# Perceiver block on one core: the second stage's heads and tails in fp32r and three slots instead of bf16 and six, masked attention begun with no barrier, and the second batch's features made during it

## The chip, the cores and the metric

The kernel runs on one core of one Trainium2 chip. The metric is the device time of a launch in microseconds (us). The engines are TensorE (PE in the profile, with PEld for its weight loads), VectorE (DVE), ScalarE (ACT), GpSimd (POOL) and SyncE (SP), which here only issues DMAs. PEclk in a row is the granted TensorE clock as a share of full speed.

## The reference

Two batches of 256 rows of width 256 (`x`) and 4096 context rows of width 128 (`ctx`) go through three blocks, 16 heads of width 16 each time:

```python
x = x + xattn(_layernorm(x), ctx, ctx)          # 256 queries x 4096 keys
x = x + attn(_layernorm(x))                     # local window + random features
x = x + ffn(_layernorm(x))                      # GQA attention, then 8 experts, top 2
```

The middle one is the one that the change is mostly about. With a window of 128 keys and M = 24 features:

```python
q_prime = exp(q_logs - max_over_features) + EPS     # log_feat = x @ proj - |x|^2 / 2, scaled
k_prime = exp(k_logs - max_over_keys_and_features) + EPS
g_scores = q_prime @ k_prime.T * SCALE + mask
global_qk = where(g_scores <= 0, 0, g_scores)
l_scores = q @ k.T * SCALE + mask
local_score = softmax(l_scores - log_norm) - global_qk * g_prime_scale
out = local_score @ v + global_out * g_prime_scale
```

The block after it has plain attention (16 query heads, 4 key heads, no mask), which the kernel runs with the same code and `masked=False`.

## The kernel before

All work is laid out by hand: each engine has its own list in a block, and semaphores order them. A Block ends with a barrier for all engines.

**Stage 1, cross attention.** There are 8 groups `g` of 4 heads of a batch, and a group's keys lie in `stack`, a buffer with the rows of three "slots" for each head (the fp32r head h, again h, and the tail l), so that one fp32r matmul yields a product of nearly fp32 precision. SP copies keys from `kparts` into the slots by DMA. The first group's (lines 431 to 438) come in 4 chunks of 1024 keys, 48 DMAs, and the second's (`load_slots`, line 369) in 2 halves, 24 DMAs; a DMA of the first waits until ACT and DVE have made that chunk's h and l. A unit of the score maxima is one matmul of 512 keys (line 753), which DVE reduces, two at a time at first (line 647), later one at a time (line 641). The scores proper (line 771) need the maxima of the whole group and the turned queries `QTx` (copied by ACT, line 596). Small jobs (`aux_of(k)`) are sprinkled over the periods `k` by the tables `V0_PERIODS`, `K1_PERIODS`, `K_PERIODS` and `V_PERIODS`: turning and projecting context rows to keys (line 807, then ACT line 592 and POOL lines 500 and 501) or values (line 812). Periods under 0 are the prologue, in which only maxima of the first group are made.

**The lead of the masked stage** is a Block of its own: stage 1's output projection and residual, layer norm, the qkv projection (line 1145, R = 0 to 3 are the four tiles of 128 rows, two for each batch), the turned q and k (`xT`, line 1156), the features' logarithms (line 1164, 128x192 a matmul), squares on ACT and DVE, the key maxima over a batch through two small transposes, and then `features_high` (ACT lines 971 and 973), `features_lower` (DVE lines 980 to 984) and copies (ACT line 992, POOL line 1000). In it q and k are split for the scores as bf16 parts, in six slots of 16 (`QSLOT = "hmhmlh"`), by `high_act` (four ACT operations a tile, lines 937 to 940), `lower_dve` (six DVE operations) and `middle_pool`.

**Masked attention** (`attention(masked=True)`, from line 1190) runs in turns `i`. Turn i makes the query-side scores of group i (`scores_q`, lines 1319 for the mask and 1324), the key-side scores and exps of group g = i - 1 (`scores_k`, lines 1338 and 1343, ACT line 1465), its features' products (lines 1358 and 1359, two bf16 matmuls a head since they use six slots too; DVE line 1531 multiplies them with the window `wmask`), and the weighted sums (line 1374). The operands are turned on PE (lines 1290 and 1292, 128x128 each, 8 for one kind of one group) into the two PSUM banks 0 and 1, in the order of `uses`, and copied out by ACT (line 1455) or DVE (line 1457); a turn into a bank waits until the last but one was copied:

```python
                        n = use_no[kind, g]
                        if n >= 2:
                            pe.wait_ge(*read(n - 2))
```

The maxima of `scores_q` (DVE line 1521) go as two more rows into q before it is turned as `QT`. The features' turned operands FQ, FK, FKL of group i are made in turn i, one turn before `features(g, ...)` uses them.

**The middle block** (residual, layer norm, q/k/v of the third stage, with the same `high_act`, `lower_dve` and `middle_pool` for each R) stands between barriers, then follow the unmasked attention and the experts' part, which the change leaves alone.

Of the kernel before, what the change touches and what calls it, by code (L numbers as in the profile page):

```python
# [15 lines left out]
P = 128  # L16
# [16 lines left out]
QSLOT = "hmhmlh"  # L33
KSLOT = "hhmmhl"
NS = len(QSLOT)
SROWS = NS * DH
MROWS = SROWS + 3

# [64 lines left out]
def build(nc, t_in, out):  # L103
# [4 lines left out]
    with ExitStack() as ctx:  # L108
# [55 lines left out]
        V2 = sb("V2", [P, RT, H * VW + 32 - VW], over="kpt", off=4 * 6144)  # L164
# [50 lines left out]
        s_slots0 = [sem(f"s_first_slots{c}") for c in range(4)]  # L215
# [57 lines left out]
        QN = view(bigw, 0, [P, RT, H, P], BF16)  # L273
        KN = view(bigw, 4096, [P, RT, H, P], BF16)
        FQ = view(bigw, 8192, [P, RT, H, P], BF16)
        FK = view(bigw, 12288, [P, RT, H, P], BF16)
        wqkvT = view(ctxw, 512, [P, KT, 3 * D])
        projb = view(ctxw, 0, [P, 8 * M])
        w1 = view(ctxw, 0, [P, E, KT, FF])
        w2 = view(bigw, 8192, [P, E, FF // P, D])  # L280
        QK = view(kw_, 0, [P, RT, 2 * D])
        fq = view(kw_, 2048, [P, RT, H, M])
        fk = view(kw_, 3584, [P, RT, H, M])
        FKL = view(kw_, 5120, [P, RT, H, M], BF16)
# [3 lines left out]
        xT = view(vgw, 0, [P, 2, KT, B * L])  # L288
        xsq = view(vgw, 2048, [P, RT, 2 * D])
        KSg = view(vgw, 0, [P, 2, 2 * GH * P], BF16)  # L290
        FQT = view(vgw, 1024, [P, 2, 2 * GH * P], BF16)
        FKT = view(vgw, 2048, [P, 2, 2 * GH * P], BF16)
        FKLT = view(vgw, 3072, [P, 2, 2 * GH * P], BF16)
# [32 lines left out]
        s_squares = sem("s_squares")  # L326
        s_logs = sem("s_logs")
        s_logs_q = sem("s_logs_q")
        s_logs_done = sem("s_logs_done")
        s_feat_exp = sem("s_feat_exp")  # L330
        s_kmax_rows = sem("s_kmax_rows")
        s_kmaxT = sem("s_kmaxT")
        s_kmax_reduced = sem("s_kmax_reduced")
        s_qk_lower = sem("s_qk_lower")
        s_qk_high = sem("s_qk_high")
        s_v_read = sem("s_v_read")
        s_feat_high = sem("s_feat_high")
        s_feat_lower = sem("s_feat_lower")
        s_feat_all = sem("s_feat_all")
# [31 lines left out]

        def wait_loaded(eng, g, half):

            if g == 0:
                for c in (2 * half, 2 * half + 1):
# [29 lines left out]
        with nc.Block() as block:  # L405
            @block.sync
            def _(sp):
# [20 lines left out]
                for c in range(4):  # L428

                    ks = slice(1024 * c, 1024 * c + 1024)  # L430
                    for part, made in (("h", s_k_high), ("l", s_k_parts)):
                        sp.wait_ge(made, 2 * c + 2)
                        for j in range(GH):
                            for n in range(len(KSL)):
                                if KSL[n] == part:
                                    sp.dma_start(stack[slot_rows(j, n), 0, j % 2, ks].bitcast(F32),
                                                 kparts[part][DH * j:DH * j + DH, ks]).then_inc(s_slots0[c], 16)
# [35 lines left out]
            def _(pool):  # L473
# [33 lines left out]
                pool.memset(projb, 0.0).then_inc(s_proj_zero, 1)  # L507

# [18 lines left out]
                pool.tensor_copy(identh[:, :], identf[:, :])  # L527
                for par in range(2):
                    wait_loaded(pool, NG - 2 + par, 1)
# [4 lines left out]
                pool.memset(QN[:, :, :, SROWS:P], 0.0)  # L534
                pool.memset(KN[:, :, :, SROWS:P], 1.0)
# [8 lines left out]
            def _(act):  # L544
# [23 lines left out]

                act.activation(rec[:, 0, 0:1], ve[:, 0:1], ACT.Exp)
# [101 lines left out]
            def _(pe):  # L671
# [159 lines left out]
                for k in range(-LEAD, KEND + 3):  # L831
                    units = units_of(k)
                    for kind, i in aux_of(k) if k < 0 else ():
                        small_job(kind, i)
# [1332 lines left out]
```

## Time and profile before

| what | value |
| --- | --- |
| median of 3 runs | 792.96 us (792.76 to 793.33) |
| profiled execution | 792.75 us, span 790.0 us |
| PE / DVE / ACT / POOL busy in the span | 87% / 68% / 61% / 13% |
| stage 1 ends, lead's first work | 466.8 us |
| masked attention's second turn begins | 525.56 us |
| masked attention ends | 610.5 us |
| unmasked attention begins, ends | 643.0 us, 690.5 us |

The span is that of the profile's records; 2.75 us of the execution lie outside it. A row of a timeline has the start in us, the length in us, the engine, the line, the operation and its tiles, xN where N alike follow one another, and in brackets the idle time ahead of it with what ended it. Matmuls are pipelined, so that N matmuls of a row take less than N times the mean of one: the row's length over N is what one costs in a stream.

### The profile page before, as it was taken

The numbers are of one execution on the slowest core, as the hardware profiler recorded it, in microseconds if no ns is written. First come the engines' busy times: TensorE is split into PE (matmuls) and PEld (weight loads), VectorE is DVE, ScalarE is ACT, GpSimd is POOL, SyncE is SP. The second block draws the span as 40 slices with busy tenths as digits, with TensorE's granted clock in tenths as the row PEclk, the third lists the DMA queues.
The fourth block names the chain that finished last, engine by engine and source line by source line (L and its number), as shares of the span: only waits on it lengthen the run. The fifth ranks groups of instructions, "written<-read, shape, count | busy, mean of one in ns | idle before, by whom it ended". The sixth has DMA issues, their size and how long they took to land. (4 is left out here: it accounts for less than half of the span.)

```text
span 790.0 us, 15517 instructions
## 1 busy us (share of the span) xinstructions
PE 684.5 (87%) x6228; PEld 426.2 (54%) x6228; DVE 541.0 (68%) x1048; ACT 481.1 (61%) x654; POOL 98.9 (13%) x167
## 2 busy tenths in 40 slices
PE   5895999999999999999999987279998548859995
PEld 4552455655555555556555555246665435448883
DVE  5696798877788777888886018967765667654223
ACT  3521587777777777777778976367665246541322
POOL 1203400012210032100005201300000020030000
PEclk9987799999999999999999999689999779977998
DMA  8669155335533562365430000060000032000000
GB/s 300 113 99 141 38 76 66 55 48 81 70 42 51 81 81 34 50 81 81 66 78 1 2 2 1 0 227 2 2 2 1 1 128 87 1 15 1 1 1 27
DMA packets 24254, 44.06 MB, mean 56 GB/s; under 512 B 9016, under 2 KB 17464, under 8 KB 21492
## 3 DMA queue, kind: packets, MB, share of 16 engines
q1 hardware_dynamic: 23352, 42.56, 30.2%
q8 instruction: 49, 0.80, 0.4%
q10 hardware_dynamic: 832, 0.53, 0.2%
q14 instruction: 21, 0.17, 0.1%
HBM read 17.13 MB, written 0.52 MB: 22 GB/s over the span
## 5 line engine op out<-in xcount | busy, mean ns | idle before, releaser
L641 DVE TENSOR_REDUCE mx<-ps 128x1 f32<-128x512 f32 x448 | 282.7, 686 | 61.6 <-PE ps L753 60.9
L577 ACT ACTIVATE PT<-ps 128x1024 f32<-128x1024 f32 x256 | 259.9, 1025 | 58.8 <-PE ps L771 58.0
L787 PE MATMUL ps<-PT,Vg 128*32 128x256 f32 x2048 | 160.7, 392 | 0.9 <-issue 0.7
L753 PE MATMUL ps<-stack,QSx 48*128 48x512 f32 x512 | 140.5, 507 | 6.1 <-DVE mx L647 2.9
L771 PE MATMUL ps<-QTx,stack 50*128 50x256 f32 x1024 | 116.0, 289 | 4.8 <-ACT QTx L596 2.5
L771 PEld LDWEIGHTS ps<-QTx,stack 50*128 50x128 f32 x1024 | 104.8, 189 | 21.5 <-ACT PT L577 8.3
L753 PEld LDWEIGHTS ps<-stack,QSx 48*128 48x128 f32 x512 | 55.9, 188 | 106.7 <-DVE mx L641 51.8
L787 PEld LDWEIGHTS ps<-PT,Vg 128*32 128x32 f32 x2048 | 42.3, 108 | 36.7 <-ACT PT L577 2.5
L1292 PE MATMUL ps<-identb,big 128*128 128x128 bf16 x464 | 36.6, 229 | 25.3 <-PEq L1009 14.3
L1521 DVE TENSOR_REDUCE Qg<-ps 128x2 f32<-128x512 f32 x64 | 41.3, 685 | 16.9 <-PE ps L1324 16.4
L1465 ACT ACTIVATE PT<-ps 128x1024 f32<-128x1024 f32 x32 | 32.8, 1026 | 24.8 <-PE ps L1343 24.8
L1292 PEld LDWEIGHTS ps<-identb,big 128*128 128x128 bf16 x464 | 30.7, 103 | 30.2 <-issue 25.6
L647 DVE TENSOR_REDUCE mx<-ps 128x2 f32<-128x1024 f32 x32 | 37.4, 1220 | 11.1 <-PE ps L753 11.1
L1455 ACT ACTIVATE Vg<-ps 128x1024 bf16<-128x1024 bf16 (+2 forms) x40 | 35.5, 892 | 13.6 <-PE ps L1292 11.6
L500 POOL CAST kpt<-kr 128x512 fp32r<-128x512 f32 x24 | 14.7, 611 | 197.6 <-ACT kr L592 154.5
L812 PEld LDWEIGHTS ps<-wv,ctxT 128*128 128x128 f32 x256 | 31.0, 191 | 12.0 <-DVE mx L641 9.9
L812 PE MATMUL ps<-wv,ctxT 128*128 128x128 f32 x256 | 37.1, 288 | 0.0
L592 ACT ACTIVATE kr<-ps,bkc 128x512 f32<-128x512 f32 x24 | 16.5, 688 | 32.9 <-PE ps L807 19.3
L608 ACT ACTIVATE Vg<-ps 128x256 f32<-128x256 f32 x64 | 21.1, 383 | 23.2 <-PE ps L812 23.2
L807 PE MATMUL ps<-ctxT,wk 128*128 128x512 f32 x48 | 31.0, 731 | 4.9 <-ACT kr L592 4.9
L501 POOL TENSOR_TENSOR kpt<-kr,kpt 128x512 f32<-128x512 f32 x24 | 30.7, 1277 | 1.9
L663 DVE RECIPROCAL rec<-ps 128x8 f32<-128x8 f32 x8 | 1.6, 203 | 35.6 <-PE ps L819 35.6
(284 smaller groups left out, 871.6 us busy)
## 6 DMA issues: line engine op xcount, KB each, us to landing
stack<-kpt SPq DMA_DIRECT2D x168, 128.0 KB, 4.6
ctxn<-in_ctx_dram SPq DMA_DIRECT2D x8, 512.0 KB, 9.9
ctxT<-in_L_ffn_w_dram SPq DMA_DIRECT2D x8, 512.0 KB, 7.6
big<-in_L_ffn_w_dram SPq DMA_DIRECT2D x8, 512.0 KB, 7.4
stack<-kpt SPq DMA_DIRECT2D x48, 64.0 KB, 2.4
kpt<-in_L_attn_Wqkv_w_dram SPq DMA_DIRECT2D x1, 768.0 KB, 4.9
X<-in_x_dram SPq DMA_DIRECT2D x1, 512.0 KB, 4.6
out_dram<-X SPq DMA_DIRECT2D x2, 256.0 KB, 2.1
```

What stands on the lines that cost most here:

```text
L577: act.activation(PTs[s % 4], ST[s % 2], ACT.Exp, scale=SCALE).then_inc(s_probs, 1)
L641: dve.tensor_reduce(mx[:, g % 2, u % 8, u // 8:u // 8 + 1], max_bank(n), AX.X, ALU.max).then_inc(s_max_reduced, 1)
L647: dve.tensor_reduce(mx[:, 0, u % 8 - 1:u % 8 + 1, u // 8], ps[:, at:at + 2, :], AX.X, ALU.max).then_inc(s_max_reduced, 2)
L753: pe.matmul(max_bank(n), QSx[t, g % 2, r // 2, :], stack[t, g % 2, r // 4, 512 * c:512 * c + 512], start=True, stop=True).then_inc(s_max_s ...
L771: return pe.matmul(ST[s % 2][:, tile, 256 * jj:256 * jj + 256], stack[rows, g % 2, jj, P * t:P * t + P], QTx[rows, g % 2, 2 * jj:2 * jj + ...
L787: mm = pe.matmul(ACC[32 * j:32 * j + 32, 0:L], Vg[:, g % 2, v0:v0 + 32], PTs[s % 4][:, L * j:L * j + L], start=(t == 0), stop=(t == SPG - 1))
L807: mm = pe.matmul(o, wk[:, P * half:P * half + P], ctxT[:, b, at:at + 512], start=True, stop=True)
L812: mm = pe.matmul(o[:, P * q:P * q + P], ctxT[:, b, P * t:P * t + P], wv[:, P * half:P * half + P], start=True, stop=True)
L1292: mm = pe.transpose(o[:, P * r:P * r + P], src[kind][:, 2 * b + q, h, :], identb[:, :])
L1455: eng.activation(o, i_, ACT.Copy).then_inc(ts["a_td_act"], 1)
L1465: act.activation(PTn[:, k, :], ps[:, 4:6, :], ACT.Exp, scale=SCALE).then_inc(ts["a_exp"], 1)
L1521: dve.tensor_reduce(nmall[:, 2 * b + q, at:at + 2], bank_of(u), AX.X, ALU.max, negate=True).then_inc(ts["a_sr"], 1)
```

## The change

- **Stage 1.** The first group's slots come in three chunks (keys 0 to 1023, 1024 to 2047, 2048 to 4095), 36 DMAs; four of them (the tails of the first chunk) are issued from ACT's queue. The tables move values later and key jobs: four of group 1's key jobs instead of two now stand in periods from 0 on. In periods under 0, a period has its maxima units right behind the small jobs, and at period 0 the scores come ahead of the units. ACT's table load for Exp moves from before the loop into the prologue. POOL makes the window and a constant `halfb` near the stage's end.
- **Lead.** Its Block, and so its barrier, is gone: its work goes into the block of the masked attention, in an order of its own (`lead_act`, `lead_pool`, DVE's and PE's lists). q and k are split into fp32r head and fp32r tail in three slots of 16 in 64 columns. The squares are added by a second matmul (`x2T` with `halfb`) into the same PSUM bank. Only batch 0's features are made ahead of the turns; batch 1's are made by DVE, ACT and POOL in turns 1 to 4.
- **Turns.** Two heads lie in one 128-row operand, at partitions 0 and 64 (QN, KN: `h:h + 2`), so that a kind takes 4 transposes in fp32 for a group. Scores are fp32r matmuls of 52 rows (48 in the unmasked stage, 50 on its key side); the mask is written only where the window can reach. Features are one fp32r matmul of 72 rows a head. Their operands FQ0, FQ1, FK0, FK1 (two heads each, 72x512) are turned and copied in the same turn that uses them. The w1 DMAs now wait for the last logarithms.
- **Middle block and unmasked attention** use the same split and pairs.

```diff
-V0_PERIODS = (-17, -16, -15, -14, -13, -12, -11, -10)
-K1_PERIODS = (-8, -7, -6, -5, -3, -2, 1, 3)
-K_PERIODS = (-4, -3, 0, 1, 4, 6, 8, 10)
-V_PERIODS = (19, 21, 23, 25, 26, 35, 39, 44)
+V0_PERIODS = (-17, -16, -15, -14, -13, -11, -9, -7)
+K1_PERIODS = (-6, -5, -4, -3, 0, 1, 3, 5)
+K_PERIODS = (-4, -4, 0, 0, 4, 4, 9, 9)
+V_PERIODS = (21, 21, 25, 25, 30, 30, 39, 39)
...
+        FIRST_KEYS = ((0, 1024), (1024, 2048), (2048, NK))
...
+                first_slots(sp, 0, "h")
+                for c in range(1, 3):
+                    first_slots(sp, c, "h")
+                    first_slots(sp, c, "l")
...
-            act.activation(slots_of(QN, R, H, 0), q_, ACT.Copy)
-            act.activation(slots_of(KN, R, nk, 0), k_, ACT.Copy).then_inc(s_qk_high, 1)
-            act.activation(slots_of(QN, R, H, 2, 3), both(q_, H), ACT.Copy)
-            act.activation(slots_of(KN, R, nk, 1, 3), both(k_, nk), ACT.Copy)
+            act.activation(slot(QN, R, 0).bitcast(F32R), q_, ACT.Copy)
+            kk = k_.unsqueeze(2).broadcast_to([P, nk, 2, DH])
...
-            link_dve(dve.tensor_tensor(rk, k_, slots_of(KN, R, nk, 0), ALU.subtract))
-            dve.tensor_copy(slots_of(QN, R, H, 3), rq)
-            link_dve(dve.tensor_copy(slots_of(KN, R, nk, 3), rk))
-            dve.tensor_tensor(slots_of(QN, R, H, 4), rq, slots_of(QN, R, H, 3), ALU.subtract)
-            link_dve(dve.tensor_tensor(slots_of(KN, R, nk, 5), rk, slots_of(KN, R, nk, 3), ALU.subtract))
-            dve.sem_inc(s_qk_lower, 1)
+            dve.tensor_tensor(slot(QN, R, 1), q_, slot(QN, R, 0), ALU.subtract)
...
+                    pe.matmul(o, xT[:, side, k, at], projb, start=True, stop=False)
+                    mm = pe.matmul(o, x2T[:, side, k, at], halfb, start=False, stop=True)
...
+                if masked and has_g:
+                    out += [("FQ0", g, "act"), ("FQ1", g, "act"), ("FK0", g, "act")]
+                if masked and has_o:
+                    out += [("O", o, "dve")]
+                if masked and has_g:
+                    out += [("FK1", g, "act")]
...
+                        for p in range(2):
+                            for a in range(2):
+                                rows = slice(HW * a, HW * a + qrows)
+                                at = L * p if masked else 0
+                                mm = pe.matmul(banks[a][:, p], QSx[rows, g % 2, 2 * p + q, :], KC[rows, g % KBUF, at:at + L],
+                                               start=not masked, stop=True, skip_group_check=True)
...
+                        for j in (2 * a, 2 * a + 1):
+                            mm = pe.matmul(o[:, L * (j % 2) + from_q(k):L * (j % 2) + L], FKT[0:3 * M, j, P * k:P * k + P],
+                                           FQT[0:3 * M, j, from_q(k):L], start=True, stop=True)
```

PE's list in one masked turn before, in the middle of the stage, reads as follows (the part from the first scores of group i to the features of group g; `kr,identh` is the mask, `identb,big` a transposition):

```order
L1319 MATMUL ps<-kr,identh 128x512
L1324 MATMUL ps<-Vg,QS 128x256 x2
L1338 MATMUL ps<-kr,identh 128x512
L1343 MATMUL ps<-QT,Vg 128x256 x2
L1338 MATMUL ps<-kr,identh 128x512
L1343 MATMUL ps<-QT,Vg 128x256 x2
L1302 MATMUL ps<-identf,OTs 128x128 x2
L1319 MATMUL ps<-kr,identh 128x512
L1324 MATMUL ps<-Vg,QS 128x256 x2
L1292 MATMUL ps<-identb,big 128x128 x8
```

And PE's list at the same place of a turn after (from the second scores of group i on; line 1298 turns features, 1317 the sums):

```order
L1337 MATMUL ps<-kr,identh 128x512 x2
L1343 MATMUL ps<-KSx,QSx 128x256 x4
L1298 MATMUL ps<-identf,big 72x128 x4
L1360 MATMUL ps<-kr,identh 128x512 x2
L1367 MATMUL ps<-QTx,KSx 128x256 x4
L1298 MATMUL ps<-identf,big 72x128 x4
L1317 MATMUL ps<-identf,OTs 128x128 x2
L1298 MATMUL ps<-identf,big 72x128 x4
L1360 MATMUL ps<-kr,identh 128x2x128 x2
L1367 MATMUL ps<-QTx,KSx 128x256 x4
L1379 MATMUL ps<-FQT,FKT 128x256 x2
```

Three of the four turns of features now stand among the scores (FQ1, FK0, FK1), and their first product (line 1379) follows them in the same turn; before, the products used what the turn before had turned.

ACT's list in one masked turn before and, in the second fence, after (1465 and 1528 are the exps, 1455 and 1518 the copies of turned operands, 1471, 1487, 1534 and 1551 the copies of sums):

```order
L1487 ACTIVATE PT<-ps 128x256
L1465 ACTIVATE PT<-ps 128x1024
L1455 ACTIVATE Vg<-ps 128x1024
L1465 ACTIVATE PT<-ps 128x1024
L1455 ACTIVATE Vg<-ps 128x1024 x2
L1455 ACTIVATE Vg<-ps 24x1024
L1471 ACTIVATE OTs<-ps 128x256
```

```order
L1518 ACTIVATE FQT<-ps 72x512
L1551 ACTIVATE PT<-ps 128x256
L1518 ACTIVATE FQT<-ps 72x512
L1528 ACTIVATE PT<-ps 128x1024
L1518 ACTIVATE FKT<-ps 72x512 x2
L1528 ACTIVATE PT<-ps 128x1024
L1518 ACTIVATE KSx<-ps 128x512
L1534 ACTIVATE OTs<-ps 128x256
```

The copies of FK0 and FK1 moved to a place between the two exps, behind the first.

PE's list after, where the lead now runs into the attention (line 1119 is qkv, 1131 turns q and k, 1282 turns the split q and k, 1306 and 1308 are the key maximum's two):

```order
L1282 MATMUL ps<-identf,big 128x128 x8
L1119 MATMUL ps<-ctxT,lnT 128x512 x2
L1119 MATMUL ps<-ctxT,lnT 128x256 x2
L1337 MATMUL ps<-kr,identh 128x2x128 x2
L1343 MATMUL ps<-KSx,QSx 128x256 x4
L1306 MATMUL ps<-identf,Qg 16x128
L1131 MATMUL ps<-identf,kpt 128x128 x8
L1308 MATMUL ps<-Qg,onesf 128x16
L1337 MATMUL ps<-kr,identh 128x512 x2
L1343 MATMUL ps<-KSx,QSx 128x256 x4
```

Before, nothing of the attention stood ahead of the lead's last matmul and its barrier; now group 0's scores stand ahead of the logarithms of batch 1.

## Rows read from the trace of the kernel before

**Rows 1.** Windows by stage: length, busy us and count of PE, PEld, DVE, ACT, POOL; PEclk, DMA share, GB/s.

```profile
79.80:91.40 11.60, 11.58 (x54) 5.78 (x58) 7.61 (x13) 4.80 (x6) 3.06 (x4) 0.53 0.19 39
...
466.80:514.70 47.90, 27.14 (x132) 19.48 (x133) 37.94 (x89) 25.22 (x48) 9.96 (x14) 0.85 0.00 1
514.70:525.50 10.80, 8.01 (x68) 5.22 (x68) 6.12 (x12) 7.40 (x9) 0.00 (x0) 0.71 0.89 314
525.50:610.50 85.00, 79.32 (x924) 54.14 (x924) 58.62 (x139) 52.65 (x64) 0.96 (x2) 1.00 0.04 14
610.50:643.00 32.50, 13.71 (x64) 11.15 (x64) 22.84 (x73) 12.55 (x30) 4.88 (x9) 0.80 0.00 1
643.00:690.50 47.50, 39.80 (x406) 25.21 (x406) 33.23 (x86) 29.27 (x40) 0.00 (x0) 0.88 0.28 90
```

**Rows 2.** Timeline of SP's DMA issues in stage 1.

```profile
17.08 31.21 SPq L436 DMA_DIRECT2D stack<-kpt  x48
...
49.63 24.54 SPq L369 DMA_DIRECT2D stack<-kpt  x24
```

**Rows 3.** Waits of POOL in the same stretch: total us, times, longest.

```profile
POOL kpt L500 <- DMA stack<-kpt: 43.2, 2, 38.8
```

**Rows 4.** Timelines of PE, DVE and ACT where the prologue of stage 1 ends.

```profile
69.76 2.07 PE L807 MATMUL ps<-ctxT,wk 128*128 128x512 f32 x2 [4.90 <-ACT kr L592]
...
43.99 13.67 DVE L647 TENSOR_REDUCE mx<-ps 128x2 f32<-128x1024 f32 x12 [0.29 <-PE ps L753]
...
73.70 3.49 DVE L647 TENSOR_REDUCE mx<-ps 128x2 f32<-128x1024 f32 x3 [6.00 <-PE ps L753]
...
79.07 0.60 ACT L596 ACTIVATE QTx<-ps 128x512 fp32r<-128x512 f32 x1 [3.35 <-PE ps L816]
```

**Rows 5.** Timeline of PE in the lead of the masked stage.

```profile
475.72 5.43 PE L1145 MATMUL ps<-ctxT,lnT 128*128 128x512 f32 x16 [0.69 <-ACT lnT L909]
...
489.42 1.94 PE L1156 MATMUL ps<-identf,kpt 128*128 128x128 f32 x16 [1.72 <-DVE V L1063]
492.37 4.14 PE L1164 MATMUL ps<-ctxT,Vg 128*128 128x192 f32 x24 [1.02 <-ACT Vg L1043]
...
514.73 1.87 PE L1292 MATMUL ps<-identb,big 128*128 128x128 bf16 x16 [14.29 <-PEq L1009]
```

**Rows 6.** Timeline of PE: the first scores of masked turns 1, 4 and 5.

```profile
525.56 0.38 PE L1319 MATMUL ps<-kr,identh 128*128 128x512 f16 x1 [0.66 <-ACT Vg L1455]
...
526.00 0.38 PE L1319 MATMUL ps<-kr,identh 128*128 128x512 f16 x1
...
558.77 0.39 PE L1319 MATMUL ps<-kr,identh 128*128 128x512 f16 x1
...
569.44 0.39 PE L1319 MATMUL ps<-kr,identh 128*128 128x512 f16 x1
```

**Rows 7.** Groups by form in the masked turns: count, busy us, mean ns, idle ahead.

```profile
L1455 ACT ACTIVATE Vg<-ps 128x1024 bf16<-128x1024 bf16 x20 | 20.5, 1024 | 8.8 <-PE ps L1292 8.0
L1292 PE MATMUL ps<-identb,big 128*128 128x128 bf16 x272 | 19.8, 219 | 0.0
...
L1465 ACT ACTIVATE PT<-ps 128x1024 f32<-128x1024 f32 x16 | 16.4, 1025 | 11.2 <-PE ps L1343 11.2
...
L1531 DVE TENSOR_TENSOR kpt<-ps,kr 128x512 f32<-128x512 f32 x16 | 11.0, 687 | 5.0 <-PE ps L1359 4.8
```

**Rows 8.** Timeline of PE: eight fp32r scores of stage 1 in a stream.

```profile
449.56 0.90 PE L771 MATMUL ps<-QTx,stack 50*128 50x256 f32 x8
```

**Rows 9.** Timeline of POOL and DVE in the middle block.

```profile
631.73 2.36 POOL L1690 TENSOR_TENSOR lnx<-lnx,biases 128x1024 f32<-128x1024 f32 x1 [104.08 <-PE ps L902]
...
632.76 1.62 DVE L950 TENSOR_TENSOR att<-kpt,big 128x256 f32<-128x256 f32 x1 [0.89 <-ACT big L938]
```

**Rows 10.** Timeline of PE: the start of two unmasked turns.

```profile
660.38 0.62 PE L1292 MATMUL ps<-identb,big 128*128 128x128 bf16 x8
...
665.50 0.62 PE L1292 MATMUL ps<-identb,big 128*128 128x128 bf16 x8
```

More of the change, by code:

```diff
@@ new lines, in lower_dve, with again_pool, features_of @@
+            for c in range(2 if gqa else 1):
+                o = KN[:, R, c:2 * GH:2, :] if gqa else KN[:, R]
+                ins = dve.tensor_tensor(o[:, :, 2 * DH:3 * DH], k_, o[:, :, 0:DH], ALU.subtract)
+            ins.then_inc(s_qk_lower, 1)
+        def again_pool(pool, R, n):
+            pool.wait_ge(s_qk_high, n)
+            pool.tensor_copy(slot(QN, R, 2), slot(QN, R, 0)).then_inc(s_qk_again, 1)
+        F_SIDES = (1, 0)
+        def features_of(b, side):
+            if side == 0:
+                return fk[b], FK[b], 2 * M, M
+            return fq[b], FQ[:, RH[b]], M, 2 * M
@@ L1383, in _ @@
+                    for i in range(1 if masked else 0, NG + 2):
                         g, o = i - 1, i - 2
@@ L1417, in _ @@
-                        if masked and has_i:
-                            rows_T("FQ", i)
-                        if not masked and i + 1 < NG:
+                            continue
+                        if has_i:
+                            scores_q(i, 0)
+                        if has_g:
+                            rows_T("QT", g)
+                            features_T("FQ0", g)
+                        if has_o:
+                            sums(o, 0, 1)
+                            sums(o, 1, 1)
@@ new lines, in _ @@
+                        if has_i:
+                            scores_q(i, 1)
+                        if has_g:
+                            features_T("FQ1", g)
+                            scores_k(g, 0)
+                            features_T("FK0", g)
+                        if has_o:
+                            sums_T("O", o)
+                        if has_g:
+                            features_T("FK1", g)
+                            scores_k(g, 1)
+                            features(g, 0, 0)
@@ new lines, in less_max_k @@
+                    def less_max_k(b):
+                        n = use_no["KB", b]
+                        dve.wait_ge(*after("a_t", n + 1))
+                        dve.tensor_copy(kls[:, b, :], bank(n)[:, 0:H]).then_inc(ts["a_td_dve"], 1)
+                        dve.wait_ge(*read(n))
+                        for q in range(2):
+                            ins = dve.tensor_tensor(fk[b][:, q], fk[b][:, q], kls[:, b, :].unsqueeze(2).broadcast_to([P, H, M]),
+                                                    ALU.subtract)
+                        ins.then_inc(s_less_k, 1)
@@ L1551, in _ @@
+                    for i in range(1 if masked else 0, NG + 2):
                         g, o = i - 1, i - 2
@@ L1583, in _ @@
                             outputs("OG", o)
+                        if masked and i == 1:
+                            key_maxima_dve(dve, 1)
                         if masked and has_g:
```

825 lines of the change are left out of this document (435 added, 390 removed).

## The prediction

> **What bounds the kernel now.** I read the windows by stage first, since the change touches stages with different limits. In masked attention PE is busy 79.3 of 85.0 us at full clock and nothing else comes near [rows 1], so it looks bound by PE. The lead has 27.1 us of PE in 47.9, then an idle PE of 14.3 us at the barrier while features are made, and the next 10.8 us still carry features work [rows 1, 5]. The middle block has 13.7 us of PE in 32.5, so its length is DVE's and ACT's chain, and the unmasked stage has 39.8 of 47.5 [rows 1]. In stage 1 only the seam between prologue and steady state is touched. There SP issues 48 small DMAs in 31.2 us, then 24 larger ones in 24.5, up to 74.2 [rows 2]; POOL waits 38.8 us for a slot DMA [rows 3]; the maxima of the first group stop for 6.0 us behind that and the scores' queries are copied only at 79.07 [rows 4].
>
> All sums are against the profiled execution, 792.75 us; it is 0.2 under the median of the runs, and I leave that difference out. A difference under 0.2% (1.6 us) can't be told from no change.
>
> **Stage 1: -4.** An SP issue costs 0.65 for 64 KB and 1.02 for 128 KB [rows 2]. After, SP issues 20 small ones and 12 large ones, 13.0 + 12.2 = 25.2 instead of 31.2, so group 1's slots come 5 to 6 us earlier, and so does POOL's next key job, and the 6.0 us hole in DVE's chain closes. It doesn't give all of that. DVE has eleven pairs of maxima behind 57.66 (43.99 + 13.67), at 1.16 each (3.49 for three): it can't end before 70.4, and ended at 77.2 [rows 4]; with the hand-over the queries come at 73 to 74 instead of 79.1, -5.5. Against it, two more key jobs (two matmuls each, about 1.1 a job at full clock, half of the 2.07 which the half clock took [rows 4]) fall in the stretch that PE bounds: +2.1. ACT's four DMA issues, 0.65 each, delay the prologue by at most 2.6 and the table load that leaves this place gives back as much. The granted clock is 0.53 in the 11.6 us after the seam, with PE busy throughout [rows 1]; a smoother prologue can shorten that by some us. I take -4, with +2 (the issues cost, the jobs cost, no hole closed) and -9 (clock back too) as bounds.
>
> **Lead: -17.9.** I compare the time of the first scores of turn 1, 525.56 before [rows 6]. After, PE has from 475.72 on: qkv 2 x 5.43 = 10.86, 16 turns 1.94 (0.12 each), logarithms 64 x 0.165 = 10.6 (32 matmuls of 128x192 more or less double the 24 in 4.14 [rows 5], as fp32 takes two records each), the split q and k of groups 0 and 1 (16 turns, 1.9), group 0's scores 1.5, the two small ones 0.3. That is 27.1; with the waits for layer norm's copies that stand already (0.7), one for DVE's split of batch 0 ahead of group 0's scores and the key maximum (about 3.2, from a walk through DVE's list), and the last copy of K (0.8), I come to 507.6. So the 14.3 us of idle PE go [rows 5], and features of batch 0 (ACT and DVE) are made under the logarithms of batch 1. Its cover is PE's 5.3 us of them; if that cover falls short, the first turns wait, which is where I put the rest: turn 1 at 13.9 and turn 2 at 13.4 (DVE has key maxima, and less-maximum work of 1.15 a tile in them), turn 3 at 11.9, with batch 1's ACT and DVE work.
>
> **Masked turns: +9.1 and +1.7.** A turn now takes 10.67 (558.77 to 569.44, [rows 6]). PE's work in a turn falls a little: 48 bf16 turns of 0.055 to 0.08 (272 of them in this window [rows 7], 16 in 1.87 at the lower clock of the lead [rows 5], 0.62 for eight alone [rows 10]) become 28 fp32 ones of 0.12 [rows 5]; scores of 256 columns cost 0.11 before and after (between 525.56 and 526.00 stand one mask, 0.22, and two scores, 0.44 in all [rows 6]; fp32r takes 0.90 for eight [rows 8]); a quarter of the mask's columns go (0.4); features halve their matmuls (-1.3 a turn). The sum is 9.2 instead of 9.6. But the turn gets a new chain. From the first scores of group i on, in PE's order:
>
> PE up to the first key-side scores: 12 scores 1.3, masks 0.9, QT, FQ0 and FQ1 12 turns 1.4, the sums of group o 0.8, together 4.5. A hand-over 0.2, exps 1.02 [rows 7], ACT's copy of FK0 0.6 (512 columns, as the QTx copy [rows 4]): 1.8. Behind it the second wait: a turn into a bank waits for the copy of the last but one; the order is FK0, O, FK1, so FK1 waits for FK0's copy. Its four turns 0.45, hand-over 0.2, copy 0.6, hand-over 0.2, the first product 0.25 and 0.2: 1.9. Then DVE's tail: products 0.69 and 0.69 [rows 7], two short ones of about 0.45 (between half and the whole of it), the sums' copy 0.36 and the copy of Q 0.65, less what overlaps, 3.2; the next scores wait for that. Sum 11.4, that is +0.75 a turn. Before, FK's copies had a turn of slack. Turns 1 to 7 take 13.9 + 13.4 + 11.9 + 4 x 11.4 = 84.8 instead of 525.56 to about 601.4, 75.9, +9 (I carry 9.1), and turns 8 and 9, of which the chain's part stays and the overlap goes, about 10.7 instead of 9.0, +1.7.
>
> The price that no row shows is the product of 128 fp32r columns in k = 1: between 0.06 (half of a 256 one) and 0.24 (two plain fp32 ones of 128 columns at 0.12). Four a turn: 0.2 to 1.0; I take 0.06, being the same operation as rows 8 with half the columns. It lies beside DVE's tail, which hides up to some 0.5; the upper end would add 0.5 a turn, 4 in all. Likewise POOL's copies of 768 columns (no row; from 0.6 to the 2.36 of a 1024-column sum [rows 9]) lie beside batch 1's wait until turn 5.
>
> A page to weigh. The pairs of scores lie at partitions 0 and 64. In stage 1's rows the fp32r scores are in such rows too, and cost 0.11 in a plain stream [rows 8]. The Trainium skill, "TensorE: Matmul & The Clock Gate", Part 3 on packing small matmuls, says that matmuls on different row groups run at the same time. By it the 16 scores of a turn would take 0.9 instead of 1.8, and the turn's chain 0.65 less, some 5 us over the stage. The row's 0.90 for eight, on row groups that alternate likewise, shows no such gain.
>
> **Middle block: -3.7.** It is DVE's chain. DVE's six operations for a tile become two (a group of about 1.6 to 0.86), ACT's four become three, and POOL no longer waits for DVE. Four tiles, of which the last two stand on the end, and the first has the 1.62 us operation beside POOL's 2.36 [rows 9], which shrinks too: 0.75 x 4 + 0.7. Bounds -1.5 (only the last tile counts) and -5.
>
> **Unmasked attention: -4.6.** A turn takes 5.12 (660.38 to 665.50 [rows 10]), and its chain goes QT's turn, DVE's copy, scores, exps 1.02 and ACT's Q copy 1.02 [rows 7] (a copy of the same form). That copy becomes 0.6; QT's 8 turns of 0.62 [rows 10] become 4 of 0.12. That is 0.5 a turn; seven turns 3.5, 0.8 for the first, 0.3 behind the last.
>
> **Sum.** -4 -17.9 +9.1 +1.7 -3.7 -4.6 = -19.4; 792.75 - 19.4 = 773.4. The experts' part is unchanged.
>
> **The rivals.**
> A: no new chain, turns of 10.3 to 10.7. PE's sum allows 9.2, and if FK1's wait hides behind other turns (or pairs overlap) the turns stay at the old length. Then the stage's +9.1 and +1.7 shrink by 5 to 8 and I get 765 to 768. For it: PE's list has the FK turns ahead of other work, and my chain has nine hand-overs, each guessed at 0.2. Against: nothing else in ACT's list lets FK0 out before the first exps. Chance 0.22, of which 0.05 that pairs overlap (0.65 a turn for eight turns, 5 us).
> B: the forecast, 773.4. Chance 0.46.
> C: the lead gives less. If the features of batch 0 aren't ready by 507.6, or DVE's less-maximum work of batch 1 holds up turns 1 to 3 (5 more us), and the seam of stage 1 gives nothing: 779 to 785. For it: before, ACT and DVE needed 14 us for just two batches' halves behind the last logarithm [rows 5]; and POOL's copies now lie beside DVE's operations, of which one of 256 columns took 1.62 beside a POOL operation [rows 9], where 512 columns take 0.69 without one [rows 7]. Eight of DVE's feature operations of 0.96 to 1.15 held up by 0.6 each would be the 5 us. Chance 0.25. The Trainium skill, "SBUF — State Buffer", section on the two separate sides, says of this that DVE and GpSimd share a port pair that is held exclusively for a whole instruction; the 1.62 agrees.
> D: slower. The granted clock was 1.00 in the masked turns with PE busy 93%, but 0.71 in the 10.8 us ahead of them and 0.53 after the prologue [rows 1]. If PE, idle more often in a turn of 11.4, is granted half (1.2 instead of 2.4 GHz) in these turns, its 9.2 are 18.4, and a turn is 7 longer. It decides from three of the eight turns on (19.4 / 7 = 2.8); all eight give 829. Against: unmasked turns with 84% busy have 0.88. Chance 0.04, and 0.03 for about no change (two turns and a half), the seam and the lead falling short.
>
> **Numbers.** 0.22 at 765 to 768, 0.46 at 773, 0.25 at 779 to 785, 0.07 beyond. The range reaches over A and C to their ends, and a little past A's, since its turns and an earlier clock in stage 1 (-9 instead of -4) can come together: 762 to 785. The likeliest's own is 768 to 778. Faster 0.93, same 0.02, slower 0.05.
>
> **What the profile after would show.** The QTx copy of group 0 at 73 to 75 and no wait of some 5 us on DVE there; no wait of PE of over 3 us between 475 and 508, and the first scores of turn 1 at 503 or so (507.6 less stage 1's 4); turns from 4 on at 11.4 with PE's wait before FK1 put down to ACT, and DVE's Q copy as the last releaser of the next scores; unmasked turns of 4.6; scores in a stream of eight at 0.9. The prediction would be wrong if turns keep 10.7 (A), if PE waits for features in turns 1 and 2 for more than 5 us (C), or if PEclk falls below 0.9 in the masked stage (D).

## The result and the profile after

The changed kernel takes 784.85 us (median of 4, 781.77 to 788.51) against 792.86 us (792.49 to 793.33) on the same chip, a ratio of 0.9898 with a 95% interval of 0.9871 to 0.9924. It is faster, as forecast, but by 8.0 us and not by 19.4. Its executions spread over 6.7 us, those of before over 0.8. The profiled one is a long one (787.77 us, span 785.7; before the span is 790.0, so 4.3 less), and the table by stage below tells of that execution.

The windows by stage of the changed kernel's profile, columns as in [rows 1]:

```profile
459.50:504.70 45.20, 41.25 (x191) 32.19 (x191) 22.96 (x55) 24.07 (x47) 6.52 (x7) 0.85 0.01 2
504.70:606.00 101.30, 85.93 (x743) 53.79 (x743) 59.84 (x137) 47.16 (x74) 1.93 (x2) 0.97 0.12 45
606.00:634.80 28.80, 13.81 (x64) 11.21 (x64) 19.81 (x63) 10.69 (x26) 4.30 (x5) 0.82 0.00 0
634.80:686.50 51.70, 47.13 (x352) 28.13 (x352) 30.96 (x70) 27.29 (x41) 0.00 (x0) 0.77 0.26 82
686.50:785.70 99.20, 79.72 (x552) 68.19 (x552) 36.48 (x91) 28.44 (x67) 6.50 (x11) 0.87 0.03 9
```

and of before, cut at the same places of the program:

```profile
467.10:525.50 58.40, 35.15 (x200) 24.68 (x200) 44.06 (x101) 32.62 (x57) 9.93 (x14) 0.82 0.17 59
525.50:610.10 84.60, 79.32 (x924) 54.14 (x924) 58.26 (x138) 52.65 (x64) 0.96 (x2) 1.00 0.04 14
610.10:643.10 33.00, 13.72 (x65) 11.19 (x66) 23.20 (x75) 12.55 (x30) 4.88 (x9) 0.80 0.00 1
643.10:692.30 49.20, 40.84 (x416) 25.53 (x416) 33.23 (x87) 29.72 (x41) 0.00 (x0) 0.89 0.27 86
692.30:790.00 97.70, 78.22 (x552) 66.98 (x552) 36.52 (x91) 28.44 (x67) 6.51 (x11) 0.88 0.03 9
```

| part | forecast | measured in the two profiles |
| --- | --- | --- |
| stage 1, end 467.1 to 459.5 | -4 | -7.6 |
| lead, to the first scores of turn 1 | -17.9 | -13.2 |
| masked turns | +10.8 | +16.7 |
| middle block | -3.7 | -4.2 |
| unmasked attention | -4.6 | +2.5 |
| experts | 0 | +1.5 |
| sum | -19.4 | -4.3 |

The PEclk column is what the reader should see first: the granted clock fell in the unmasked stage from 0.89 to 0.77, and in the lead it is 0.85 though PE is busy 41.25 of 45.20 us there. The lead's idle PE of 14.3 us [rows 5] is gone. The rest is in the turns. PE's timeline of one masked turn of the changed kernel, from its first scores (546.03) to the next (558.33):

```profile
546.03 0.38 PE L1337 MATMUL ps<-kr,identh 128*128 128x256 f16 x2 [0.77 <-DVEq L1609]
...
550.54 0.51 PE L1367 MATMUL ps<-QTx,KSx 52*128 52x256 f32 x4
550.97 0.63 PE L1298 MATMUL ps<-identf,big 128*72 128x128 f32 x4
551.44 0.38 PE L1317 MATMUL ps<-identf,OTs 128*128 128x128 f32 x2
552.64 0.63 PE L1298 MATMUL ps<-identf,big 128*72 128x128 f32 x4 [0.82 <-ACT FKT L1518]
...
554.05 0.47 PE L1379 MATMUL ps<-FQT,FKT 72*128 72x256 f32 x2
...
558.33 0.38 PE L1337 MATMUL ps<-kr,identh 128*128 128x256 f16 x2 [0.77 <-DVEq L1609]
```

and ACT's and DVE's in the same turn:

```profile
551.08 1.02 ACT L1528 ACTIVATE PT<-ps 128x1024 f32<-128x1024 f32 x1 [0.28 <-PE ps L1367]
...
552.00 0.58 ACT L1518 ACTIVATE FKT<-ps 72x512 fp32r<-72x512 f32 x1
...
553.31 0.59 ACT L1518 ACTIVATE FKT<-ps 72x512 fp32r<-72x512 f32 x1 [0.72 <-PE ps L1298]
...
554.56 0.69 DVE L1604 TENSOR_TENSOR kpt<-ps,kr 128x512 f32<-128x512 f32 x1 [2.33 <-PE ps L1379]
```

This is the forecast's chain, row for row: PE to the key-side scores (550.97), exps, FK0's copy, PE's wait of 0.82 for it, FK1's turn and copy, the first product at 554.05, DVE's tail, a wait of 0.77 put down to DVE. It is 12.3 long, not 11.4; before, a turn was 10.67 [rows 6]. PE's own work in a turn didn't fall. The windows of one turn before and, in the second fence, after, have 10.40 and 10.59 us of it:

```profile
558.77:569.44 10.67, 10.40 (x126) 7.30 (x125) 7.48 (x18) 6.76 (x9) 0.00 (x0) 1.00 0.01 2
```

```profile
546.03:558.33 12.30, 10.59 (x97) 6.85 (x98) 7.91 (x18) 6.77 (x11) 0.83 (x1) 1.00 0.01 1
```

### The profile page after: what moved, and what is told of

Read it like the earlier page. It is cut to its first block and busy times, and to the rows that moved or that the text cites. A ratio compares the mean times of both kernels' runs of the same rounds, so it can differ in the third digit from the quotient of the medians.

```text
span 785.7 us, 14929 instructions
## 1 busy us (share of the span) xinstructions
PE 700.2 (89%) x5974; PEld 436.7 (56%) x5974; DVE 515.4 (66%) x974; ACT 462.7 (59%) x651; POOL 98.6 (13%) x167
## 5 line engine op out<-in xcount | busy, mean ns | idle before, releaser
L776 PE MATMUL ps<-stack,QSx 48*128 48x512 f32 x512 | 137.8, 508 | 5.3 <-DVE mx L670 3.8
L794 PE MATMUL ps<-QTx,stack 50*128 50x256 f32 x1024 | 113.5, 288 | 4.8 <-ACT QTx L619 2.5
L1528 ACT ACTIVATE PT<-ps 128x1024 f32<-128x1024 f32 x32 | 32.8, 1025 | 17.2 <-PE ps L1367 16.7
L835 PE MATMUL ps<-wv,ctxT 128*128 128x128 f32 x256 | 33.9, 283 | 0.9 <-ACT ctxT L610 0.9
L1282 PE MATMUL ps<-identf,big 128*128 128x128 f32 x176 | 30.2, 313 | 4.1 <-PEq L1734 3.6
L1604 DVE TENSOR_TENSOR kpt<-ps,kr 128x512 f32<-128x512 f32 (+1 forms) x32 | 17.7, 553 | 21.1 <-PE ps L1379 19.3
L1282 PEld LDWEIGHTS ps<-identf,big 128*128 128x128 f32 x176 | 22.2, 159 | 10.4 <-issue 4.2
```

The lines of the kernel that those rows point to most:

```text
L776: pe.matmul(max_bank(n), QSx[t, g % 2, r // 2, :], stack[t, g % 2, r // 4, 512 * c:512 * c + 512], start=True, stop=True).then_inc(s_max_s ...
L794: return pe.matmul(ST[s % 2][:, tile, 256 * jj:256 * jj + 256], stack[rows, g % 2, jj, P * t:P * t + P], QTx[rows, g % 2, 2 * jj:2 * jj + ...
L835: mm = pe.matmul(o[:, P * q:P * q + P], ctxT[:, b, P * t:P * t + P], wv[:, P * half:P * half + P], start=True, stop=True)
L1282: mm = pe.transpose(o[:, L * p + P * q:L * p + P * q + P], T[:, 2 * b + q, h:h + 2, :].rearrange("p h d -> p (h d)"), identf[:, :])
L1528: act.activation(PTn[:, k, :], ps[:, 4:6, :], ACT.Exp, scale=SCALE).then_inc(ts["a_exp"], 1)
```

## The experiments

Each run's stages are read from its own profile, of one execution; ratios are against the kernel before on the same chip, while the medians of different runs come from several chips. For stage 1 I use one more number, since the clock's half level there lasts for different times: the time from the copy of QTx of group 0 to the stage's end, less (120 - start) x (1 - PEclk of the window from the copy to 120), called "corrected" below. Before it is 382.3, after 377.9. PEclk has two decimals, so it is good to some 0.3.

**The slots of the first group**, `s_slots_old`: `first_slots` for four chunks, all from SP's queue.

```diff
-        FIRST_KEYS = ((0, 1024), (1024, 2048), (2048, NK))
+        FIRST_KEYS = tuple((1024 * c, 1024 * c + 1024) for c in range(4))
...
-                    if c == 2:
-                        first_slots(act, 0, "l")
```

> The changed kernel with the first group's slots issued as before (four chunks, 48 DMAs, all from SP's queue), its new tables of periods kept. If the 7.6 us by which stage 1 ends earlier (467.1 to 459.5) come from the shorter DMA queue, the queries' copy moves back from 75.9 to 79 or later and stage 1 ends at 463 to 467. If they come from the tables, stage 1 still ends near 460.

Median 784.57, ratio 0.9896 (0.9876 to 0.9917), so the time of the whole kernel doesn't change. The QTx copy is at 78.97 (75.89 with the new slots, 79.07 before), the stage ends at 461.8 and not at 463 to 467, corrected 378.3. The 3.1 us at the seam can't be put down to the DMA queue from this pair alone, because the copy moves with the granted clock. In ten profiles with the new slots and the new tables of the first two groups it comes anywhere from 71.64 (`b_og_late`) to 77.66 (`t_both`). The windows from 45 us to the copy, of `t_q_act`, `t_both`, `s_slots_old` and the kernel before, one in each fence, show it in their PEclk:

```profile
45.00:73.79 28.79, 21.22 (x83) 11.51 (x82) 26.64 (x26) 5.22 (x12) 7.36 (x8) 0.77 0.91 140
```

```profile
45.00:77.66 32.66, 26.45 (x82) 13.24 (x82) 26.67 (x26) 5.33 (x11) 7.50 (x8) 0.60 0.83 135
```

```profile
45.00:78.97 33.97, 26.21 (x82) 12.48 (x82) 25.97 (x26) 5.22 (x12) 7.33 (x8) 0.58 0.78 119
```

```profile
45.00:79.07 34.07, 23.77 (x82) 10.18 (x80) 25.96 (x26) 6.60 (x14) 7.43 (x9) 0.77 0.83 123
```

At 0.77 the copy comes at 73.79 with the change and at 79.07 before, which is 5.3 less; at 0.60 and 0.58 it comes at 77.66 and 78.97, which leaves 1.3 for the slots. How much of the 5.3 is the queue's stays open. In POOL's waits, the wait for a slot DMA (40.2 us) is back where the changed kernel has 31.4 at most, for ACT:

```profile
POOL kpt L503 <- DMA stack<-kpt: 40.2, 1, 40.2
```

**The tables.** `s_tables_old` takes all four tables as before, `s_kv_old` only `K_PERIODS` and `V_PERIODS`.

> The changed kernel with the old tables of periods, its new slot DMAs kept. By the forecast the tables cost about 2 us (two more key jobs in the stretch that PE bounds), so stage 1 would end at 457 to 458. By the rival, that the new tables let PE run through the prologue's end without a hole and so bring the full clock back sooner, it ends at 463 to 467.

> The changed kernel with only the tables of the later groups' key and value jobs (K_PERIODS, V_PERIODS) as before, the first two groups' tables new. Taken from the QTx copy of group 0 to the end of stage 1, less half of the stretch at half clock, the runs so far give 378.1 (new tables) and 381.2 to 381.9 (old ones). If the pairs of jobs in one period are what saves it, this gives 381 to 382; if it is the first two groups' tables, 378.

| | median, ratio | QTx copy | stage end | corrected |
| --- | --- | --- | --- | --- |
| before | | 79.07 | 467.1 | 382.3 |
| changed | 784.85, 0.9898 | 75.89 | 459.5 | 377.9 |
| all tables old | 783.40, 0.9889 (0.9849 to 0.9929) | 75.72 | 469.0 | 381.3 |
| later tables old | 788.73, 0.9940 (0.9912 to 0.9968) | 75.98 | 467.4 | 384.4 |

The end at 469.0, outside both ranges expected, is mostly clock: half the clock was granted from about 72 to 100 in that execution, and from 73 to 87 in the changed kernel's. Its median, 783.4, says nothing clear against 784.85. The corrected numbers pull the tables apart: with the later tables old, the first two groups' new tables cost 3.1 (384.4 - 381.3; I had +2.1 for two key jobs more), and the new later tables save 6.5 (384.4 - 377.9), for which I had nothing. The medians agree in direction only: the ratio with the later tables old is 0.9940 against 0.9898, and the two intervals just overlap.

What is saved is PE time. In the later tables two jobs share a period and stand side by side in PE's list. PE's timeline at a value job, with the row behind it, before:

```profile
243.94 1.16 PE L812 MATMUL ps<-wv,ctxT 128*128 128x128 f32 x8
245.03 0.50 PE L753 MATMUL ps<-stack,QSx 48*128 48x512 f32 x2
```

and two such jobs in the changed kernel:

```profile
202.95 2.05 PE L835 MATMUL ps<-wv,ctxT 128*128 128x128 f32 x16
204.93 0.50 PE L776 MATMUL ps<-stack,QSx 48*128 48x512 f32 x2
```

From start to start one job takes 1.09 us and two take 1.98, so a pair saves 0.20. Two key jobs do the same: 1.05 us alone (168.09 to 169.15, before) and 1.91 as a pair (165.28 to 167.19, after). The 12 pairs of value jobs and 8 of key jobs make about 4.0 of the 6.5 (an estimate from these rows); which work gives the rest I haven't isolated. With the later tables old PE's busy time in these jobs is that of before again (27.8 and 18.0 us between 120 and 450, against 24.6 and 15.9). That it is the change from one kind of matmul to another that is saved is my reading, and only argued.

**The chain of a turn.** `t_fk_early` turns FK0 ahead of the first key-side scores and copies it ahead of the exps:

```diff
                             features_T("FQ1", g)
+                            features_T("FK0", g)
                             scores_k(g, 0)
-                            features_T("FK0", g)
...
+                            copy_T(act, "FK0", g)
                             exps(g, 0)
-                            copy_T(act, "FK0", g)
```

> The changed kernel with FK0 turned ahead of the first key-side scores and copied ahead of the first exps. Theory: a masked turn of 12.3 us is a chain (PE up to those scores, exps, FK0's copy, FK1's turn and copy, first product, DVE's tail). The first exps then start 0.47 later, but FK1 needs no longer wait for FK0's copy behind them, and features begin some 0.5 earlier: turns of 11.8, the stage 4 us shorter. Rival: PE's own work (10.5 busy in 12.3) sets the turn, and nothing changes beyond 0.1.

`t_q_act` takes Q's copy from DVE's tail to ACT:

```diff
...
-                        if masked and i + 1 < NG:
-                            copy_T(dve, "Q", i + 1)
...
                         if masked and i + 1 < NG:
+                            copy_T(act, "Q", i + 1)
                             copy_T(act, "K", i + 1)
```

> The changed kernel with Q of group i + 1 copied by ACT ahead of K, not by DVE between the last two products, in turns 1 to 6. Theory (DVE's tail is the end of the chain, with a wait of 0.77 on PE before each turn's first scores): the tail loses 0.6, the turn takes 11.7 to 11.8, the stage 3 to 4 us less. Rival: PE's work bounds the turn, nothing changes; or ACT's two copies end as late as DVE's did, under 0.2 a turn.

`t_both` has both edits.

> The changed kernel with both earlier edits: FK0 turned and copied ahead of the first key-side scores and exps, and Q copied by ACT. Alone they gave turns of 11.65 and 11.7 instead of 12.3. If the chain theory holds and the two lie in different parts of the chain, their gains add until PE's own work (10.5 us) bounds: turns of 11.0 to 11.1, the stage some 9 us under the changed kernel's 101.3. Rival: each only moves the end to the same other wait, and together they give 11.6.

| | median | ratio, interval | turn | masked stage |
| --- | --- | --- | --- | --- |
| changed | 784.85 | 0.9898, 0.9871 to 0.9924 | 12.3 | 101.3 |
| FK0 early | 777.34 | 0.9800, 0.9766 to 0.9833 | 11.65 | 96.4 |
| Q by ACT | 777.88 | 0.9815, 0.9773 to 0.9858 | 11.7 | 96.9 |
| both | 772.24 | 0.9731, 0.9676 to 0.9786 | 11.05 | 90.9 |

The gains are a little larger than expected alone (0.65 and 0.6 a turn, against 0.5 and 0.5 to 0.6), and they add, as the chain says, down to where PE itself bounds. The waits of PE over two turns with both edits, at 552 to 574, are what the chain leaves:

```profile
PE ps L1360 <- ACT PT L1528: 0.6, 2, 0.3
PE ps L1337 <- DVEq L1611: 0.3, 2, 0.2
```

That is under 0.5 a turn, so PE's own work is some 10.6, as the window of the changed kernel's turn has it. It isn't the 9.2 of the forecast, hence even an ideal order of the new turn wouldn't beat the 10.67 of before by much.

**One step further in DVE's tail**, `b_og_late`: both edits, and the copy of the features' sums behind the second product.

> Both edits of the turns, and DVE copies the features' sums (0.36 us) behind the second product, not ahead of it. If DVE's tail is still on the chain, a turn of 11.05 loses up to 0.3; if PE's 10.5 and the hand-overs bound it, nothing changes.

The turn grew from 11.05 to 11.42 (median 771.28, 0.9742, 0.9718 to 0.9767, not distinct from `t_both`). A miss. Its row shows a wait that `t_both` doesn't have: K's turn waits for the bank that this copy frees. It is 0.27 of the 0.37.

```profile
559.14 0.66 PE L1282 MATMUL ps<-identf,big 128*128 128x128 f32 x4 [0.27 <-DVE kpt L1620]
```

**Do pairs on two row groups overlap?** `r_same_rows` exchanges the loops, so that successive scores use the same rows.

```diff
-                        for p in range(2):
-                            for a in range(2):
+                        for a in range(2):
+                            for p in range(2):
...
```

> The changed kernel with the two loops around the scores exchanged, so that successive matmuls of a group of four go to the same rows (0 to 63 twice, then 64 to 127 twice) and not to alternate ones. By the forecast's reading of the rows (0.107 a score, no overlap), nothing changes: unmasked turns of 4.88, masked 12.3. By the rule that matmuls on different row groups run side by side, the four cost up to twice as much now: unmasked turns, which PE bounds, grow by some 1.7.

Median 784.47, ratio 0.9869 (0.9799 to 0.9938); masked turns of 12.32, and in the unmasked stage at full clock a turn of 4.88 as before the exchange (its first scores of a turn at 655.57, 660.47, 665.35). The four take 0.51 in either order:

```profile
665.35 0.51 PE L1343 MATMUL ps<-KSx,QSx 48*128 48x256 f32 x4
```

So nothing overlaps here, and the forecast was right to go by its row [rows 8]. The Trainium skill, "TensorE: Matmul & The Clock Gate", Part 3 on packing small matmuls, says that matmuls on different row groups run at the same time; no row here agrees with it for matmuls of 48 to 52 rows and 256 columns.

**The clock in the lead.** In the changed kernel half the clock stands behind a wait of 2.36 us, PE's timeline:

```profile
489.50 0.28 PE L1306 MATMUL ps<-identf,Qg 128*16 128x128 f32 x1
492.14 1.09 PE L1131 MATMUL ps<-identf,kpt 128*128 128x128 f32 x8 [2.36 <-DVE kpt L1087]
```

and the window behind it:

```profile
492.10:499.90 7.80, 7.76 (x30) 6.50 (x31) 4.62 (x9) 5.04 (x9) 2.96 (x4) 0.57 0.01 2
```

`c_fill_lead` fills the wait:

```diff
                         key_max_T("KM", 0)
+                        pe.wait_ge(s_v_read, 3)
+                        for n in range(18):
+                            pe.transpose(ps[:, 7, 384:512], X[:, 0, 0:P], identf[:, :])
                         qk_T_pe(pe, 1)
```

> The changed kernel with 18 further transposes (about 2 us, into a bank nothing reads) where PE waits 2.4 us in the lead behind group 0's first scores; the half clock stood right behind that wait (492 to 499) in all profiles. If the idle PE brings it, the clock stays at 1 there and the lead is 2 to 3 us shorter, 41 to 42 instead of 44. If it comes anyway, the lead stays at 44.

The clock stays at full where it had fallen, and the lead is 41.6 long; PE's timeline and the lead's window:

```profile
487.52 2.13 PE L1433 MATMUL ps<-identf,X 128*128 128x128 f32 x18
490.05 1.09 PE L1131 MATMUL ps<-identf,kpt 128*128 128x128 f32 x8 [0.40 <-DVE kpt L1087]
```

```profile
458.50:500.10 41.60, 38.86 (x209) 30.35 (x210) 22.28 (x55) 23.86 (x47) 6.21 (x7) 0.96 0.01 3
```

Useless work of 2 us made the stretch 2.5 us shorter, against 44.1 in most other profiles. All 12 profiles of changed kernels that leave the wait unfilled have half the clock at its end or just behind it, and the two that fill it (this one and `b_lead` below) don't. In the time of the whole kernel the gain isn't clear of the noise: the median is 778.87, the ratio 0.9851 (0.9820 to 0.9883) against 0.9898 (0.9871 to 0.9924).

**The clock in the unmasked stage.** `before_again` is the kernel before, profiled once more. `c_fill_mid` puts 24 transposes at the end of PE's list in the middle block; `c_fill_more` puts 30 there, and 8 and 7 into the first two waits of the unmasked stage.

> The kernel before once more, for a second profile. In the first, half the clock was granted from 643.1 to about 654 in the unmasked attention (which took 49.2 us); in six profiles of changed kernels for 18 to 26 us. If that is a matter of the program, this profile has 10 to 13 us again and the stage takes 49 to 50. If it is chance, the stretch may be anything from 10 to 26 and the stage up to 53.

> The changed kernel with 24 further transposes on PE (into a bank nothing reads) at the end of the middle block, where PE idles 3.6 us ahead of the barrier. Theory: the unmasked attention took 51.6 us instead of the 42.9 forecast since its first 25 us had the half clock, and the clock hangs together with the idle PE ahead of it; with the fill the granted clock in that stage is nearer to 1 and the stage takes 44 to 47. Rival: the clock falls there whatever PE did just before, the stage stays at 49 to 52.

> The changed kernel with the middle block's end filled (30 transposes) and the first two waits of PE in the unmasked attention too (8 and 7 transposes). In the lead a filled wait kept the full clock; 24 transposes ahead of the barrier alone did not here, where waits of 0.8 us follow on both sides. If the waits at the stage's start bring the fall at 1.5 us behind it, the clock now stays at 1 and the stage takes 43 to 45 instead of 49 to 52. Rival: what counts is the thin work of the whole middle block (13.8 us of PE in 28.9), which the fill changes little: half clock for 17 to 24 us again, 49 to 52.

The second profile of before (791.67) repeats the first: half the clock from 640 to 654, the stage 48.9. In the 13 profiles of changed kernels without the later fill, half the clock begins 1.0 to 1.8 us behind the stage's start (in two of them 0.7 and 1.4 ahead of it) and lasts 13.7 to 23.9 us. The stage's length goes with it: 47.6 with the shortest stretch, 49.0 to 49.3 in six profiles with 17, 51.7 in two with 23.9. That is 0.35 to 0.5 us for each us more at half clock. The fill ahead of the barrier alone changed nothing, as the rival said (stage 51.7, the time 781.81, ratio 0.9845, 0.9792 to 0.9897, not distinct from the changed kernel's). With two waits behind it filled too, the stage took 46.9 and not the 43 to 45 expected (779.95, ratio 0.9812, 0.9768 to 0.9855): the full clock was kept up to 643, and half the clock lasted 6.8 us. It began 2.9 us behind the end of a wait of 0.99 that I hadn't filled; that this wait brought it is likely, but no run shows it.

```profile
635.10:682.10 47.00, 42.75 (x367) 25.40 (x367) 30.85 (x70) 27.08 (x41) 0.00 (x0) 0.93 0.28 90
```

**All that helped.** `b_first_old` is `t_both` with the first two groups' tables as before, the later pairs kept; `b_lead` adds the fill of the lead.

> Both edits of the turns, and the tables of the first two groups (V0, K1) as before, while the pairs of later jobs stay. Corrected for the clock, stage 1 behind the QTx copy gave 377.9 to 378.3 with all tables new, 381.3 with all old, 384.4 with only the later ones old: the first two groups' new tables cost 3.1, the pairs save 6.5. If these add, this gives 374.8 to 375.5 and the kernel is 3 us faster than with both edits of the turns alone (772.2), about 769.

> Everything that helped: FK0 early, Q copied by ACT, the first two groups' old tables with the later pairs, and the filled wait in the lead (alone 2.5 us of the lead). If they add, 2.5 us under 769.0: 766 to 767, and ahead of both kernels.

`b_first_old` takes 768.98 (0.9703, 0.9673 to 0.9732), corrected stage 1 376.2, 0.7 above the expected range: beside the later pairs the first groups' new tables cost 1.7 (377.9 - 376.2), and not the 3.1 they cost beside the old later tables. Beside `t_both` its ratio is 0.003 lower, with intervals that overlap, so the 3 us are read from the medians and the profile and not shown by the ratio. The lead of `b_lead` is the only one with the full clock throughout, and it took 40.0:

```profile
454.70:494.70 40.00, 37.30 (x209) 29.11 (x209) 22.28 (x55) 23.74 (x47) 6.21 (x7) 1.00 0.01 3
```

`b_lead` takes 766.93 (765.13 to 770.93), ratio 0.9667 (0.9634 to 0.9699): 26 us ahead of the kernel before on its chip, and 2.3% of the time less than the change as it was made.

## Why the prediction missed

**Where it was right.** The sign; the lead's mechanism and its length at full clock (40.5 forecast, 40.0 in `b_lead`); the seam at equal clock (-5.5 forecast, -5.3 measured); the new chain of the masked turn in its order and its two waits; the middle block (-3.7 against -4.2); no overlap of pairs. The median, 784.85, lies just inside the range, where the prediction has rival C. That is luck, since C's reason, features that come late, is not what happened: PE's waits on DVE in turns 1 and 2 are 3.8 us in all, and turn 1 took 13.8 us where 13.9 were forecast.

**The step that failed: the clock.** The walk that comes to 507.6 has every matmul of the lead at full clock, and the unmasked stage's -4.6 has its new turns cost at half clock what the old ones did. The lead is forecast at 40.5 us (58.4 - 17.9) and took 45.2; with one wait filled it took 41.6, and at full clock 40.0. The misses are the half clock at 459.5 to 465.8 (before, the same work ran at full) and at 493 to 500. The unmasked stage is forecast at 44.6 between these cuts (49.2 - 4.6; the 42.9 in an expectation above goes by the shorter window of [rows 1]) and took 51.7. The kernel before had its half clock there partly over an idle PE (it fell at 640, three us before the stage's first matmul), and its first turns waited on DVE and ACT anyway. The changed kernel has PE busy 23.44 of the stage's first 25.50 us at a PEclk of 0.53, and pays 0.35 to 0.5 us for each us more of half clock. Rival D had the clock, but in the masked turns, where it stayed at 1.00 from turn 3 on.

In the profiled execution the sum is off by 15.1 us. By these readings (an estimate from the stages' rows) the clock makes some 12 of them: 4.7 in the lead, about 5 in the unmasked stage, 1.4 in masked turn 2, 1.0 in the experts' part. The masked turn makes 4.5, the unmasked turn 2, half a us in the experts' part has no cause that I know, and stage 1 and the middle block give back 4.1.

**The term of the turn, mis-sized.** 11.4 against 12.3. By its pieces: PE up to the first key-side scores 4.5 against 4.94 (546.03 to 550.97), exps to the first product's start 3.25 against 3.08 (to 554.05), and from there to the next first scores 3.65 against 4.28 (to 558.33). In this last piece DVE's products and copies run from 554.56 to 558.16, 3.6 with a wait of 0.22 among them, where I had 3.2, and the hand-overs at both ends take 0.7 where I had 0.45. (The first piece's terms add up to 4.4, which I carried as 4.5.) PE's sum was wrong on both sides: 9.2 against 10.6 after, and 9.6 against 10.4 before, so PE's work grew where I had it fall. Two of its prices are known to be too low. Features of 256 columns cost 0.155 each and those of 128 cost 0.14 to 0.17, and not 0.1 and 0.06; they lie halfway between my two bounds. Two masks side by side take 0.53, not 0.44. Turn 2 took 15.2 and not 13.4, with half the clock from 517 to 523.8; in `r_same_rows`, where it had the full clock, it took 13.8.

**The unmasked turn.** At full clock it takes 4.88, not 4.6: I shortened its chain and didn't add up PE's work. The windows at full clock have PE busy 22.44 of 24.70 us before (655.3 to 680), 4.65 a turn, and 18.21 of 19.00 after (661 to 680), 4.68 a turn. The forecast went below that. It is a miss of 0.28 a turn, 2 us of the 7.

**Stage 1.** The terms written down give -5.5 + 2.1 = -3.4, which I took as -4. -5.5 at the seam was -3.2 in the profiled execution and -5.3 at the clock of the profile before, +2.1 for the key jobs was +1.7 to +3.1, and the pairs of jobs in the tables, which I read as a mere shift, saved 6.5.

**What stays open.** Why half the clock lasts 17 us in one profile and 24 in another in the unmasked stage; this makes 2.4 us there, and no second profile of the changed kernel shows where the rest of the 6.7 us lies by which its executions differ. Of the 1.5 us more in the experts' part, 1.0 comes with 3.4 us more at half clock (98.2 in `c_fill_lead`, 99.2 here); the other 0.5 no run isolates. Open too is which part of the seam's gain the shorter DMA queue makes.

## What to carry to other kernels

When a change takes waits out of a stage, price the stage twice, at the full and at half clock, and see what PE did just ahead of it: a stage that was waiting anyway hides a low clock, one that PE bounds pays for most of it, and, as in this lead, a wait of 2 us in front of dense work can be dearer than filling it. When a chain is shortened, add up the busiest engine's work again, with the new forms at their own prices. When a table puts jobs into other periods, look at which come to stand side by side, not only at when they run.

## What the runs showed of the hardware

Filling one wait of 2.36 us of PE with 18 transposes kept the granted clock at full over the next 8 us and made the kernel's lead 2.5 us shorter, though the work was useless. In the unmasked stage, filling one wait of several did nothing (51.7), and filling three gave 46.9. A job of fp32 matmuls for keys or values takes 1.05 to 1.09 us when it stands alone among fp32r ones, and two side by side take 1.91 to 1.98. Matmuls of 48 to 52 rows on two row groups in turn take 0.107 to 0.11 a piece, as on one.

A DVE operation of 8 columns grew from 0.17 to 0.78 beside a POOL copy, DVE's timeline and POOL's of the changed kernel:

```profile
497.02 0.78 DVE L1594 TENSOR_TENSOR big<-Qg,big 128x8 f32<-128x8 f32 x1
...
510.38 0.17 DVE L1594 TENSOR_TENSOR big<-Qg,big 128x8 f32<-128x8 f32 x1
```

```profile
496.94 0.83 POOL L1015 COPY big<-big 128x768 f32<-128x768 f32 x1 [5.47 <-ACT big L1004]
```

It ends when the copy does (497.80 and 497.77). The Trainium skill, "SBUF — State Buffer", section on the two separate sides, says that DVE and GpSimd share a pair of ports, which one instruction holds alone until it ends; the row agrees. In the turns it doesn't show: the turn with a POOL copy in it takes 12.30, the next one without any 12.29.
